# A two-layer graph and mixture kernel: table in two parts, scatters spread out, eight row buffers, weights requested before rows

**Profile.** One profiled execution on the slowest core, in us unless ns is written; L12 is line 12 of the kernel. 1 busy time (PEld: TensorE's weight loads), 2 busy tenths in 40 slices (PEclk: granted clock), 3 DMA queues, 4 the chain that ended last, 5 costly groups with the idle time before them and its releaser, 6 DMA issues.

```text
span 627.0 us, 9840 instructions
## 1 busy us (share of the span) xinstructions
PE 580.8 (93%) x2896; PEld 480.1 (77%) x2896; DVE 382.0 (61%) x1032; ACT 389.3 (62%) x753; POOL 202.4 (32%) x210
## 2 busy tenths in 40 slices
PE   4888999999999999999999999999999799999980
PEld 3656887887887888788788877878897679889870
DVE  5777767666666655765755577575465734444473
ACT  4576674665476566647556664755787657677650
POOL 3242601231310240122123016012255675556542
PEclk9999999999999999999999999999999989999996
DMA  8665654555664575556456666547677647787884
GB/s 311 225 203 169 199 177 142 174 183 177 179 196 145 174 218 157 174 174 198 136 188 204 192 197 190 162 162 220 207 223 237 195 146 230 260 261 220 261 304 152
DMA packets 46060, 124.27 MB, mean 198 GB/s; under 512 B 7136, under 2 KB 13024, under 8 KB 46016
## 3 DMA queue, kind: packets, MB, share of 16 engines
q1 hardware_dynamic: 41184, 113.84, 57.4%
q0 software_dynamic: 4544, 9.38, 4.1%
q10 hardware_dynamic: 288, 0.52, 0.2%
HBM read 106.02 MB, written 17.69 MB: 197 GB/s over the span
## 4 chain that ended last, share of the span: by engine, by line
PE 65%; DVE 11%; DMA 9%; ACT 5%; issue 5%; POOL 3%; SPq 1%; POOLq 0%; DVEq 0%; ACTq 0%
PE up L589 9%; PE up L591 8%; PE up L590 8%; PE acc L589 8%; PE acc L591 8%; PE acc L590 8%; PE ty L699 4%; DMA results<-tyr,xr 4%; DMA wbuf<-wraw 4%; PE lay L590 3%; PE lay L591 3%; PE lay L589 3%; DVE Al L887 2%; POOL results L549 2%; ACT Ah L744 1%
## 5 line engine op out<-in xcount | busy, mean ns | idle before, releaser
L887 DVE TENSOR_TENSOR Al<-raw,Ah 128x512 fp32r<-128x512 f32 x256 | 180.2, 724 | 74.4 <-ACT Ah L744 72.9
L744 ACT ACTIVATE Ah<-raw 128x512 fp32r<-128x512 f32 x256 | 157.3, 631 | 84.0 <-PE up L591 41.8
L589 PE MATMUL up<-Ah,Xh 128*128 128x512 f32 x256 | 103.7, 405 | 16.4 <-DVE Al L887 12.7
L549 POOL DMA_INDIRECT results<-tyr,xr x78 | 82.9, 1063 | 76.2 <-DVE tyr L1139 63.1
L589 PE MATMUL acc<-Ah,Xh 128*128 128x512 f32 x256 | 101.7, 397 | 0.7 <-DVE Al L887 0.7
L541 POOL DMA_INDIRECT slots<-rowsrc,slots x64 | 68.4, 1069 | 104.7 <-DVE slots L1033 82.8
L591 PE MATMUL up<-Ah,Xl 128*128 128x512 f32 x256 | 100.9, 394 | 0.0
L590 PE MATMUL up<-Al,Xh 128*128 128x512 f32 x256 | 100.8, 394 | 0.0
L591 PE MATMUL acc<-Ah,Xl 128*128 128x512 f32 x256 | 99.9, 390 | 0.0
L590 PE MATMUL acc<-Al,Xh 128*128 128x512 f32 x256 | 99.8, 390 | 0.0
L699 PE MATMUL ty<-th,wbuf 128*128 128x256 f32 x312 | 74.5, 382 | 0.0
(11 more groups left out here) (169 smaller groups left out, 846.6 us busy)
## 6 DMA issues: line engine op xcount, KB each, us to landing
raw<-adj_l SPq DMA_DIRECT2D x128, 512.0 KB, 3.5
wbuf<-wraw SPq DMA_DIRECT2D x39, 516.0 KB, 4.1
xr<-slots SPq DMA_DIRECT2D x39, 130.0 KB, 3.0
yin<-results SPq DMA_DIRECT2D x14, 256.0 KB, 5.3
slots<-empty SPq DMA_DIRECT2D x8, 390.0 KB, 4.5
xraw<-x_rows SPq DMA_DIRECT2D x8, 256.0 KB, 5.2
x2raw<-x_rows SPq DMA_DIRECT2D x8, 256.0 KB, 5.4
xres<-x_rows SPq DMA_DIRECT2D x8, 256.0 KB, 4.4
```

The costliest lines, as they stand in the source:

```text
L549: pool.indirect_dma_start(out=result_rows[:, :], in_=tyr[:, i % YR, a * D:a * D + D], in_offset=None, out_offset=bass.IndirectOffsetOnAxis ...
L589: pe.matmul(ps, wh, ih, start=start, stop=False)
L744: return nc.scalar.activation(dst, src, ACT.Copy)
L887: return nc.vector.tensor_tensor(dst, src, f(hi), ALU.subtract)
```

**Timings so far.**

| | before |
|---|---|
| median of 3 runs | 629.65 us (629.25 to 630.3) |
| profiled execution, its own time | 628.78 us |
| its span in the trace | 627.0 us |
| PE busy | 580.8 us, 93% |
| DVE / ACT / POOL busy | 382.0 / 389.3 / 202.4 us |
| DMA moved | 124.27 MB, mean 198 GB/s |
| weights of one tile (wbuf) | 516.0 KB, 39 times, 4.1 us to landing |
| rows of one tile (xr) | 130.0 KB, 39 times, 3.0 us to landing |

**Reference program.**

```python
def reference(x, adj, ...):
    # conv(x1): ax = adj @ x1; h = ax + (1 + eps) * ax; 3 times h = relu(h @ W[i].T + b[i])
    x = x + concat(conv1(layernorm(x)), conv2(x2)) @ Wm.T + bm
    n = layernorm(x)
    scores, idx = top_k(n @ Wg.T + bg, 2)          # 8 experts, two per row
    p = softmax(scores)
    out = 0
    for e in range(8):
        h = relu(n @ W1[e].T + b1[e])              # 128 -> 512
        y = h @ W2[e].T + b2[e]                    # 512 -> 128
        out = out + combine[:, e] * y
    return x + out
```

**Change tried.** It makes these edits. The second table is computed in two parts, the lengths behind the tile work of turn 11 and the rest behind that of turn 12, where it was computed whole ahead of the tile work of turn 11. The eight scatters of the last block's rows are made three, three and two in turns 11, 12 and 13, before the result scatters of each turn. There are eight row buffers instead of six. SyncE asks for a tile's weights before its rows. The product of the second layer alternates between two PSUM banks. The result scatter waits for each half tile by itself. The last tile's down product is issued ahead of a return. The kept rows are loaded in halves over 16 turns. The last block's sums are loaded by SyncE instead of ScalarE.

```diff
--- before.py
+++ after.py
@@ -69,7 +69,7 @@
 TILES = (TOP * MT + E * EMPTY // TS + SPARE, 1)
 SEG = 2 * E
 WR = 4
-XR = 6
+XR = 8
 YR = 4
 WS = 2 * HID
 BS = 8
@@ -90,12 +90,13 @@
          15: ["norm_b"], 17: ["normT"], 19: ["gates"], 21: ["top_a"], 22: ["top_b"], 24: ["rank"], 26: ["close"]}
 LAST_CHAIN = {0: ["h0"], 1: ["layer1"], 2: ["layer2"], 3: ["layer3"], 4: ["merge"], 5: ["rows"],
               6: ["norm_a", "norm_b"], 7: ["normT"], 8: ["gates"], 9: ["top_a"], 10: ["top_b"],
-              11: ["rank", "close"]}
+              11: ["rank", "close_a"], 12: ["close_b"]}
 ROWS_AHEAD = KT - 6
 TURN_AHEAD = KT - 2
 KEEP_TURN = 20
 SPARE_TURN = 12
 LAST_KEEP_TURN = 8
+ROWS_PARTS = (0, 3, 6, 8)
 SPLIT_W = (30, 33)
 FIRST_CHAIN = {0: ["h0"], 2: ["layer1"], 4: ["layer2"], 7: ["layer3"], 10: ["merge"], 12: ["rows"], 13: ["norm_a"],
                14: ["norm_b"], 16: ["normT"], 18: ["gates"], 20: ["top_a"], 21: ["top_b"], 23: ["rank"]}
@@ -266,6 +267,7 @@
             return ap.rearrange("p (j e) -> p j e", e=E)
 
         sums = [upP, acc]
+        tyP = [ty, acc[1]]
 
 
         small_in = sem("small_in")
@@ -410,12 +412,13 @@
                 if i + 2 < ALL_TILES:
                     if i + 2 == FIRST_TILE[1]:
                         group_ready(1)
+                    load_weights(i + 2)
                     load_rows(i + 2)
-                    load_weights(i + 2)
-                if FIRST_TILE[1] <= i < FIRST_TILE[1] + BLOCKS:
-                    j = i - FIRST_TILE[1]
+                if FIRST_TILE[1] <= i < FIRST_TILE[1] + 2 * BLOCKS:
+                    j, part = (i - FIRST_TILE[1]) // 2, (i - FIRST_TILE[1]) % 2
+                    at = slice(part * NB // 2, part * NB // 2 + NB // 2)
                     sp.wait_ge(keep_out, 16 * (j + 1))
-                    sp.dma_start(kept[:, j, :], keepd[j, :, 0:NB]).then_inc(kept_in, 16)
+                    sp.dma_start(kept[:, j, at], keepd[j, :, at]).then_inc(kept_in, 16)
                 if i == SETTLED_TILES + 2:
                     stored_by(sp, SETTLED_TILES)
                 if SETTLED_TILES + 2 <= i < SETTLED_TILES + 2 + CLOSED:
@@ -471,7 +474,8 @@
             for b in range(CLOSED):
                 store_out(b)
             stored_by(sp, ALL_TILES)
-            load_sums(sp, CLOSED)
+            for b in range(CLOSED, BLOCKS):
+                load_sums(sp, b)
             for b in range(CLOSED, BLOCKS):
                 store_out(b)
             sp.wait_ge(out_dma, 16 * BLOCKS)
@@ -534,18 +538,19 @@
                 pool.wait_ge(rows_made, 4 * j + 3)
                 nc.gpsimd.tensor_scalar(goal[:, :, :], goal[:, :, :], float(NB), None, ALU.add).then_inc(rows_made, 1)
 
-            def scatter(j):
-
-                pool.wait_ge(slots_done, j + 1)
-                for p in range(TOP * JT):
+            def scatter(j, first=0, last=TOP * JT):
+
+                if first == 0:
+                    pool.wait_ge(slots_done, j + 1)
+                for p in range(first, last):
                     pool.indirect_dma_start(
                         out=slot_rows[:, :], in_=rowsrc[p // JT][:, p % JT, :], in_offset=None,
                         out_offset=bass.IndirectOffsetOnAxis(ap=slots[:, p:p + 1], axis=0)).then_inc(scattered, 16)
 
             def give_back(i):
 
-                pool.wait_ge(t_out, i + 1)
                 for a in range(TA):
+                    pool.wait_ge(t_out, TA * i + a + 1)
                     pool.indirect_dma_start(
                         out=result_rows[:, :], in_=tyr[:, i % YR, a * D:a * D + D], in_offset=None,
                         out_offset=bass.IndirectOffsetOnAxis(
@@ -570,10 +575,12 @@
                 if j == CLOSED - 1:
                     pool.wait_ge(empty_out, 16 * SPARE)
                     name_empty(TOP * N, EMPTY, EA)
+            ranked = [i for _, _, stages, i in plan(BLOCKS) if "rank" in stages][0]
             for _, _, stages, i in plan(BLOCKS):
-                if "rank" in stages:
+                if i == ranked:
                     pool.wait_ge(empty_out, 16 * (SPARE + E))
-                    scatter(BLOCKS - 1)
+                if ranked <= i < ranked + len(ROWS_PARTS) - 1:
+                    scatter(BLOCKS - 1, *ROWS_PARTS[i - ranked:i - ranked + 2])
                 if i >= 2:
                     give_back(i - 2)
                 if "normT" in stages:
@@ -693,16 +700,16 @@
 
             def down_tile(i):
                 pe.wait_ge(t_relu, 2 * i + 2)
-                wait(pe, t_y, i)
+                wait(pe, t_y, i - 1)
                 for c in range(HC):
                     at = slice((c % 2) * TS, (c % 2) * TS + TS)
-                    last = pe.matmul(ty[:, 0:TS], wbuf[:, i % WR, HID + c * P:HID + c * P + P],
+                    last = pe.matmul(tyP[i % 2][:, 0:TS], wbuf[:, i % WR, HID + c * P:HID + c * P + P],
                                      th[:, i % 2 * 2 + c // 2, at], start=c == 0, stop=c == HC - 1)
                 last.then_inc(t_down, 1)
 
             def return_tile(i):
                 pe.wait_ge(t_y, i + 1)
-                wait(pe, t_out, i)
+                wait(pe, t_out, TA * i)
                 for a in range(TA):
                     last = pe.transpose(back[:, a * P:a * P + P], tyT[:, i % 2, a * P:a * P + P], ident[:, :])
                 last.then_inc(t_rows, 1)
@@ -712,11 +719,13 @@
                     turn_tile(i + 1)
                 if 0 <= i < ALL_TILES:
                     up_pair(i, 0)
+                if i == ALL_TILES:
+                    down_tile(i - 1)
                 if i >= 2:
                     return_tile(i - 2)
                 if 0 <= i < ALL_TILES:
                     up_pair(i, 1)
-                if 1 <= i <= ALL_TILES:
+                if 1 <= i < ALL_TILES:
                     down_tile(i - 1)
 
             def body(b, par, turns):
@@ -833,7 +842,7 @@
             def sum_tile(i):
                 wait(act, t_rows, i - 1)
                 act.wait_ge(t_down, i + 1)
-                nc.scalar.activation(tyT[:, i % 2, :], ty[:, 0:TS], ACT.Identity,
+                nc.scalar.activation(tyT[:, i % 2, :], tyP[i % 2][:, 0:TS], ACT.Identity,
                                      bias=wbuf[:, i % WR, WS + HC:WS + HC + 1]).then_inc(t_y, 1)
 
             def tiles(i):
@@ -876,9 +885,6 @@
             bodies(act, body)
             for i in range(FULL_TILES, ALL_TILES + 2):
                 tiles(i)
-            stored_by(act, ALL_TILES)
-            for b in range(CLOSED + 1, BLOCKS):
-                load_sums(act, b)
 
 
         @block.vector
@@ -1034,7 +1040,7 @@
                     if isinstance(j, int) and j == BLOCKS - 2:
                         nc.vector.tensor_copy(ends_at[:, :], nextslot[0:1, :]).then_inc(ends_known, 1)
                 elif name == "close":
-                    close_full() if j < BLOCKS - 1 else close_rest()
+                    close_full()
 
             table_steps = [0]
 
@@ -1092,20 +1098,23 @@
-            def close_rest():
...
+            def close_lengths():
+
                 then(nc.vector.tensor_tensor(tokens, nextslot[:, :], bases[:, :], ALU.subtract))
...
                 then(nc.vector.tensor_reduce(s_ends, wide_s[:, :, :], AX.X, ALU.add))
+
+            def close_rest():
...
                 nc.vector.tensor_tensor(s_starts, s_ends, lens[:, :], ALU.subtract)
...
@@ -1136,9 +1145,8 @@
                     dve.wait_ge(t_stored[i % YR], 16 * TA * used(i - YR, YR))
                 dve.wait_ge(t_rows, i + 1)
                 for a in range(TA):
-                    last = nc.vector.tensor_scalar(tyr[:, i % YR, a * D:a * D + D], back[:, a * D:a * D + D],
-                                                   xr[:, i % XR, a, AT_PROB:AT_PROB + 1], None, ALU.mult)
-                last.then_inc(t_out, 1)
+                    nc.vector.tensor_scalar(tyr[:, i % YR, a * D:a * D + D], back[:, a * D:a * D + D],
+                                            xr[:, i % XR, a, AT_PROB:AT_PROB + 1], None, ALU.mult).then_inc(t_out, 1)
 
             def weights_low(i):
                 dve.wait_ge(t_whi, i + 1)
@@ -1147,19 +1155,23 @@
             def sum_up(b):
 
                 if b == 0:
-                    dve.wait_ge(kept_in, 16 * BLOCKS)
+                    dve.wait_ge(kept_in, 16 * 2 * BLOCKS)
                 dve.wait_ge(y_in[b], 16 * TOP)
                 nc.vector.tensor_tensor(kept[:, b, :], kept[:, b, :], yin[:, b, 0, :], ALU.add).then_inc(sum_step, 1)
                 dve.wait_ge(sum_step, b + 1)
                 nc.vector.tensor_tensor(kept[:, b, :], kept[:, b, :], yin[:, b, 1, :], ALU.add).then_inc(summed, 1)
 
-            def tiles(i):
+            def tiles(i, stages=()):
                 if i + 1 < ALL_TILES:
                     turned_tile(i + 1)
                 if i >= 2:
                     returned_tile(i - 2)
                 if i + 1 < ALL_TILES:
                     weights_low(i + 1)
+                if "close_a" in stages:
+                    close_lengths()
```

(17 more changed lines are left out.)

**Outcome.** Change in run time: +3.4%.

| | before | after |
|---|---|---|
| median | 629.45 us (627.52 to 630.3, 4 runs) | 652.77 us (647.74 to 654.2, 4 runs) |
| ratio | | 1.0343, 95% interval 1.0309 to 1.0376 |
| profiled execution, its own time | 628.78 us | 652.99 us |
| span of its trace | 627.0 us | 651.2 us |
| PE busy | 580.8 us | 591.0 us |

The kernel is 3.4% slower. The two traces are cut at the same three events: the start of the VectorE instruction that makes the low half of the transposed rows (tTl) of tile 0, of tile 11 and of tile 38. It comes once in every turn, so the spacing of two of them is the length of a turn.

A forecast was written before the change was run, and what follows sets the result against it. An undisturbed turn was taken as TensorE-bound at 3.60 us, the changed one as bound by rows behind the weight-slot wait at 4.9 us. 25 turns give +32 us, less 13, less 2: +17, 647 us, range 633 to 663.

The forecast's parts named there:

- The length of a turn: Tile turns 12 to 36: a turn can't be shorter than 4.9 us, against 3.6 us undisturbed; 25 turns give +32 us.
- the way to a faster kernel that was named: Tile turns: rows land at 2.0 us, a turn takes 4.1 us, 629 us or a little less; faster by over 0.2%: 0.11.
- the assumed 2.8 us: Rows' landing in the tile turns: estimated 2.8 us with less full queues but 516 KB of weights just ahead.
- The losses swallowed: Between 490 and 610 us: 13 us of old losses are swallowed by the longer turns or go, leaving about +19 us.
- the +17.0 that the forecast had for the whole kernel: Whole kernel: +32 less 13 gives about +19 us; 2 off for turns where other work hides the rows: +17.
- The term that was missing: Part ahead of the tile turns: the prediction's sum has no term for it.
- the 13 us at stake: Between 490 and 610 us: 9.8 us of TensorE idle plus at most 3.6 us of clock, aimed at by the helpful edits.
- the nothing that was forecast: Tail behind the last tile: counted as unchanged.

**Why the prediction was right in its size and where its steps missed.**

The prediction was 647 us (633 to 663) for the measured 652.77: slower, because asking for weights before rows puts the rows behind a wait for a free weight slot.

**The main cause.** That is what happened. With the order alone undone, the changed kernel took 630.07 us in place of 652.77, so the order costs 22.7 us; made alone in the old kernel, it took the time from 630.13 to 646.75 us. TensorE waits for rows at the start of most turns (25.7 us on the matmul of the transpose, 4.0 us before), and the mean turn from tile 12 on is 4.72 us in place of 3.91. A fifth weight buffer, with weights still asked for first, restores turns of 3.6 us at an unchanged landing of 3.4 us from the issue of the rows (634.68 us in all). So it is the wait on SyncE, not the transfer of the weights, that delays the rows. The Trainium skill, "DMA: Bandwidth & Descriptors", section "Anatomy of one DMA — SWDGE (gpsimd) path", says that DMA engines don't wait on semaphores and that such a wait happens on the issuing sequencer before dispatch. By that, every load behind a wait on SyncE is held with it. The trace agrees: ScalarE's last use of the old weights (tyT) ended at 550.12 us, the new weights were asked for at 550.29 and the rows at 551.40.

**The length of a turn.** Forecast was that no turn can be shorter than 4.9 us, worked out as 0.91 us from the start of the turn to the weight issue, 1.09 us to the row issue, 2.8 us of landing and 0.1 us. This step missed twice, in opposite senses. The landing is 3.4 us, not 2.8; the shortest was 2.8 us, so the way to a faster kernel that was named, with landings of 2.0 us, didn't open. And the sum doesn't repeat in every turn: the weight slot is freed by the end of the turn before, so idle time at the start of a turn doesn't push the next request back. The loop closes over two turns, 8.97 us with a landing of 3.27 us: rows, one full turn of 3.8 us, tyT, weights, rows. Turns of 3.8 us, shorter than the forecast allowed, alternate with turns of about 5 us. With the right loop and the assumed 2.8 us a turn would have come to about 4.25 us, with the right landing and the assumed loop to 5.5 us (both estimates from these rows). That the mean of 4.72 us still lies near 4.9 is luck: the two errors partly cancel, and turns held up for other reasons, such as 6.47 us at the first tile of the second table, lift the mean above the 4.49 us of the loop.

**The losses swallowed.** Forecast was that some 13 us of losses in the old turns are absorbed or go. In size that fits: against 27 turns of 3.60 us, the old kernel loses 110.2 - 97.2 = 13.0 us from tile 11 to 38 and the new one 127.2 - 97.2 = 30.0 us, and the difference is the +17.0 that the forecast had for the whole kernel. Swallowing itself shows in the five turns up to tile 16, where the old kernel lost 8.3 us: there the order made alone added nothing (25.88 us against 26.25). Behind tile 16 it added 16.9 us in 22 turns. How much of the other 4.8 us of old losses it swallowed there, no run separates.

**The term that was missing.** The forecast put the part ahead of the tile turns at nothing. There the kernel lost 6.7 us, and that is about the whole distance from 647 to 652.8. Two more row buffers move every array that lies behind them by 2,080 bytes a partition, and the graph's matmuls then start 233 ns apart, not 228; a block of 32 turns takes 54.6 us, not 53.6. The old kernel with nothing but an unused buffer of that size took 636.02 us against 629.7.

**What the helpful edits were worth.** They did help in the turns, by less than the 13 us at stake. With the order undone, tile 11 to tile 38 takes 105.9 us against 110.2 before. Up to tile 16 that kernel has gained 8.6 us (17.66 us from tile 11 against 26.25). With six row buffers in place of eight the stretch takes 21.64 us, so 4.0 us of the gain come with the two extra buffers and 4.6 us with the other edits. Of these the split table is the likely one. In the old kernel VectorE worked on the table from 493.94 to 499.78 us, and its work on the transposed rows of tile 12 (tTl, once a turn) came right behind, 8.56 us after that of tile 11:

```profile
493.94 0.15 DVE L1103 TENSOR_TENSOR count<-nextslot,bases 128x8 f32<-128x8 f32 x1
...
499.61 0.17 DVE L1128 TENSOR_TENSOR tab<-tt 1x22 int32<-1x22 f32 x1
499.71 0.41 DVE L887 TENSOR_TENSOR tTl<-tin,tTh 128x256 fp32r<-128x256 f32 x1
```

With the table split and rows first, that turn takes 2.69 us. The split was never undone by itself, so its share isn't shown. At tiles 17 and 18 the kernel with the order undone gives back 4.9 us, because the scatters, spread over three turns, end at 518.06 us and the first rows of the second table must wait for them; with the scatters made together and six row buffers, those two turns took 3.60 us each. The 4.3 us that are left in the turns, and 1.2 us behind tile 38, are outweighed in this trace by the 7.6 us lost ahead of the first tile, and the medians, 630.07 against 630.13 us, can't be told apart. With six buffers and rows first the kernel is 0.4% faster than the old one, 627.34 us against 629.7. In the changed kernel as it stands, the time behind the last tile differs from the old one by -0.7 us, close to the nothing that was forecast.

**What to carry to other kernels.**

On a queue that issues in order, look at what each request waits for before changing the order: put the request whose wait ends first, and whose data is wanted first, in front, or give the blocking one another buffer. To cost such a reorder, follow the whole loop from the freed slot back to itself and count how many turns it spans, instead of adding one turn's delays. And compare the stretches in which nothing was edited. If they moved, ask whether arrays have moved: an unused buffer in the old kernel, as here, tests that by itself.

**What the runs showed of the hardware that was not expected.**

A shift of 2,080 bytes a partition in SBUF of the arrays behind the row buffers slows the 128x512 matmuls of the graph by 2%: 233 ns from start to start in place of 228, at a granted clock of 1.00 in both. The graph's stationary operands (Xh, Xl) are among the shifted arrays; its moving operands (Ah, Al) lie ahead of the row buffers and didn't move. In eight kernels the block period is 53.6 us with six row buffers and no padding (four kernels) and 54.6 to 54.7 us with a shift of 2,080 bytes (three kernels) or of 6,208 (the one with five weight buffers). Which array it is, and what property of its address, stays open.
